# Moving the channel mix into the attention's block, batch by batch with the layer normalization

## What was changed

The function `channel_mix` is gone. Its instructions stand in the attention's block behind the last `add`, so there is no end of a block and no barrier between them and the normalization. ScalarE takes all 8 roots first; then each engine's loop goes by batches and holds the steps of the normalization and of the mix in turn. The banks 0 and 1 take the turned tiles and the key products by turns, so the turning of batch b+1 waits for the square of batch b-1. The arithmetic, tile sizes and counts of instructions on data stay. A switch `STAGES`, which was always at its full setting, is removed.

```diff
-def attention(core, g, rot, cm):
+def attention(core, g, rot, cm, out):
...
                 @block.tensor
...
+                    def mix_values(b):
+                        pe.wait_ge(d_ka, b + 1)
+                        if b >= 2:
+                            pe.wait_ge(d_rv, b - 1)
+                        for t in range(KT):
+                            mm = nc.tensor.matmul(bank(4 + b % 2)[:, t * P:(t + 1) * P], ka[:, b % 2, t * P:(t + 1) * P],
+                                                  wT[:, 2, :], start=True, stop=True)
+                        mm.then_inc(d_v, 1)
+
+                    def mix_inputs(b):
+                        pe.wait_ge(d_mx, 2 * b + 2)
+                        if b >= 2:
+                            pe.wait_ge(d_ka, b - 1)
+                            pe.wait_ge(d_sig, b - 1)
+                        nc.tensor.matmul(bank(b % 2), wT[:, 1, :], mix[:, b % 2, 1, :],
+                                         start=True, stop=True).then_inc(d_k, 1)
+                        for t in range(KT):
+                            mm = nc.tensor.matmul(bank(2 + b % 2)[:, t * P:(t + 1) * P],
+                                                  mix[:, b % 2, 0, t * P:(t + 1) * P], wT[:, 0, :], start=True, stop=True)
+                        mm.then_inc(d_r, 1)
...
+                    ln.turn(pe, 0)
                     for b in range(B):
-                        ln.turn(pe, b)
+                        if b + 1 < B:
+                            if b >= 1:
+                                pe.wait_ge(d_ka, b)
+                            ln.turn(pe, b + 1)
+                        mix_inputs(b)
+                        if b >= 1:
+                            mix_values(b - 1)
+                    mix_values(B - 1)
...
                 @block.gpsimd
...
+                    for b in range(B):
+                        pool.wait_ge(d_rv, b + 1)
+                        xb = g.x[:, b * KT:(b + 1) * KT, :].rearrange("p a c -> p (a c)")
+                        nc.gpsimd.tensor_tensor(xb, xb, rv[:, b % 2, :], ALU.add).then_inc(d_o, 1)
...
                 @block.scalar
...
+                    def mix_prev(b):
+                        act.wait_ge(ln.s_ev, b + 1)
+                        if b == 0:
+                            act.wait_ge(s_ya, B)
+                        for i in range(2):
+                            if b >= 1:
+                                act.wait_ge(d_mx, 2 * b - 1 + i)
+                            nc.scalar.activation(prev(i), xT[:, b, 0:T], ACT.Copy, scale=imu[:, i:i + 1]).then_inc(d_pv, 1)
...
+                    for b in range(B):
+                        ln.std(act, b)
                     for b in range(B + 2):
                         if b < B:
-                            ln.std(act, b)
+                            ln.normalize(act, b)
                         if 1 <= b <= B:
-                            ln.normalize(act, b - 1)
+                            ln.evacuate(act, b - 1)
+                            mix_prev(b - 1)
                         if b >= 2:
-                            ln.evacuate(act, b - 2)
+                            mix_evacuate(b - 2)
...
                 @block.vector
...
-                    for b in range(B):
+                    def mix_tokens(b):
+                        for i in range(2):
+                            dve.wait_ge(d_pv, 2 * b + i + 1)
+                            if b >= 2:
+                                dve.wait_ge((d_r, d_k)[i], b - 1)
+                            v.scalar_tensor_tensor(out=mix[:, b % 2, i, :], in0=xT[:, b, 1:1 + T], scalar=mu[:, i:i + 1],
+                                                   in1=prev(i), op0=ALU.mult, op1=ALU.add).then_inc(d_mx, 1)
+
+                    def square(b):
+                        dve.wait_ge(d_rel, b + 1)
...
+                    for b in range(2):
                         ln.scale(dve, b)
                         ln.normalize_dve(dve, b)
...
+                    for b in range(B):
+                        mix_tokens(b)
+                        if b + 2 < B:
+                            ln.scale(dve, b + 2)
+                            ln.normalize_dve(dve, b + 2)
                         if b >= 1:
-                            act_k(dve, b - 1)
+                            square(b - 1)
                         if b >= 2:
-                            gate(b - 2)
-                act_k(dve, B - 1)
-                gate(B - 2)
-                gate(B - 1)
+                            gate(b - 2)
+                    square(B - 1)
+                    gate(B - 2)
+                    gate(B - 1)
```

More of the change, by code:

```diff
@@ L1981, in attention @@
             NPAIR = B * KT
+            xT = g.xT
+            wT, mu, imu = cm.wT, cm.mu, cm.imu
+            mix = ab("D_mix", [P, 2, 2, T])
+            prev = lambda i: bank(6 + i)
+            rel, ka = ab("D_rel", [P, 2, T]), ab("D_ka", [P, 2, T])
+            r_, rv = ab("D_r", [P, 2, T]), ab("D_rv", [P, 2, T])
+            d_pv, d_mx, d_k, d_r, d_rel, d_ka, d_sig, d_v, d_rv, d_o = (
+                core.sem("D_" + n) for n in ("prev", "mixed", "k", "r", "relu", "kact", "sig", "v", "rv", "o"))
+            out_v = out.rearrange("b (t p) c -> b p t c", p=P)
             ln = Norm(core, g, "U_ln", (0, 1), dve_tiles=3)
@@ L1985, in attention, with _ @@
             with nc.Block() as block:
+                @block.sync
+                def _(sp):
+                    for b in range(B):
+                        sp.wait_ge(d_o, b + 1)
+                        sp.dma_start(out_v[b], g.x[:, b * KT:(b + 1) * KT, :]).then_inc(g.s_out, 16)
+                    sp.wait_ge(g.s_out, 16 * B)
                 @block.tensor
                 def _(pe):
+                    def mix_values(b):
[17 more added lines that the diff above has]
+                        mm.then_inc(d_r, 1)
                     def scores(p):
@@ L2089, in _, with mix_evacuate @@
                             nc.scalar.copy(dst, src).then_inc(s_pe1, 1)
+                    def mix_prev(b):
[6 more added lines that the diff above has]
+                            nc.scalar.activation(prev(i), xT[:, b, 0:T], ACT.Copy, scale=imu[:, i:i + 1]).then_inc(d_pv, 1)
+                    def mix_evacuate(b):
+                        act.wait_ge(d_k, b + 1)
+                        if b >= 2:
+                            act.wait_ge(d_ka, b - 1)
+                        nc.scalar.activation(rel[:, b % 2, :], bank(b % 2), ACT.Relu).then_inc(d_rel, 1)
+                        act.wait_ge(d_r, b + 1)
+                        if b >= 2:
+                            act.wait_ge(d_rv, b - 1)
+                        nc.scalar.activation(r_[:, b % 2, :], bank(2 + b % 2), ACT.Sigmoid).then_inc(d_sig, 1)
+                    for b in range(B):
+                        ln.std(act, b)
                     for b in range(B + 2):
                         if b < B:
-                            ln.std(act, b)
+                            ln.normalize(act, b)
                         if 1 <= b <= B:
-                            ln.normalize(act, b - 1)
+                            ln.evacuate(act, b - 1)
+                            mix_prev(b - 1)
                         if b >= 2:
-                            ln.evacuate(act, b - 2)
+                            mix_evacuate(b - 2)
                 @block.vector
@@ new lines, in square, with gate @@
+                    def square(b):
+                        dve.wait_ge(d_rel, b + 1)
+                        if b >= 2:
+                            dve.wait_ge(d_v, b - 1)
+                        v.tensor_tensor(ka[:, b % 2, :], rel[:, b % 2, :], bank(b % 2), ALU.mult).then_inc(d_ka, 1)
+                    def gate(b):
+                        dve.wait_ge(d_v, b + 1)
+                        dve.wait_ge(d_sig, b + 1)
+                        if b >= 2:
+                            dve.wait_ge(d_o, b - 1)
+                        v.tensor_tensor(rv[:, b % 2, :], r_[:, b % 2, :], bank(4 + b % 2), ALU.mult).then_inc(d_rv, 1)
@@ L2132, in _ @@
+                    for b in range(2):
                         ln.scale(dve, b)
                         ln.normalize_dve(dve, b)
[L2136 to L2201, removed]
-                        if b >= 1:
[L2203 to L2228, removed]
-                        if b >= 2:
[L2230 to L2233, removed]
-                        act_k(dve, b - 1)
-                    if b >= 2:
-                        gate(b - 2)
-                act_k(dve, B - 1)
-                gate(B - 2)
-                gate(B - 1)
[L2241 to L2246, removed]
@@ L2249 @@
+                    for b in range(B):
+                        mix_tokens(b)
+                        if b + 2 < B:
+                            ln.scale(dve, b + 2)
+                            ln.normalize_dve(dve, b + 2)
+                        if b >= 1:
+                            square(b - 1)
+                        if b >= 2:
```

(11 more changed lines are left out.)

## What the kernel has to compute

```python
x = x + _L1_attn_ref(_layernorm(x), ...)     # softmax attention, 2 heads, 512 keys
x = x + _L1_ffn_ref(_layernorm(x), W_r, W_k, W_v, mu_r, mu_k)

def _L1_ffn_ref(x, W_r, W_k, W_v, mu_r, mu_k):          # x is normalized here
    x_prev = concatenate([zeros((B, 1, C)), x[:, :-1, :]], axis=1)
    xr = mu_r * x + (1.0 - mu_r) * x_prev
    xk = mu_k * x + (1.0 - mu_k) * x_prev
    r = sigmoid(einsum('btc,dc->btd', xr, W_r))
    k = einsum('btc,dc->btd', xk, W_k)
    return r * einsum('btc,dc->btd', square(relu(k)), W_v)
```

## Where the time went without the edit

| what | before |
|---|---|
| time of 3 runs | 806.62 us (805.92 to 806.94) |
| profiled execution: its own time / its span | 803.37 us / 801.6 us |
| PE, DVE, ACT, POOL busy over the span | 652.2, 581.6, 360.1, 428.4 us |
| last evacuation of a turned bank begins | 769.13 us |
| first instruction of the channel mix (ACT L2204) | 770.64 us |
| last add on POOL (L2246, two together) | 796.45 us, 2.48 us long |
| granted TensorE clock, 755.0 to 770.6 us | 0.63 |
| granted TensorE clock, 770.6 to 777.9 us | 0.62 |
| four turned 128x128 tiles in the attention (PE L2005, at 745.18 us) | 0.63 us |

### One profiled run, no edit

One profiled execution on the slowest core, in us unless ns is written; L12 is line 12 of the kernel. 1 busy time (PEld: TensorE's weight loads), 2 busy tenths in 40 slices (PEclk: granted clock), 3 DMA queues, 4 the chain that ended last, 5 costly groups with the idle time before them and its releaser, 6 DMA issues. The chain is left out here.

```text
span 801.6 us, 12792 instructions
## 1 busy us (share of the span) xinstructions
PE 652.2 (81%) x3893; PEld 487.2 (61%) x3893; DVE 581.6 (73%) x2035; ACT 360.1 (45%) x769; POOL 428.4 (53%) x415
## 2 busy tenths in 40 slices
PE   3893964777677577779999799999769989999777
PEld 2341733575465366678565799999354546666556
DVE  4995799999999999972744444433694766767567
ACT  1784743243233323253323655554261166565485
POOL 2400666979989798941077033333403567676304
PEclk9998798899999888985999899999988999999969
DMA  4276490000000005000911500000400000000003
GB/s 123 45 161 135 75 163 0 1 1 1 1 27 1 27 1 146 27 27 2 290 50 51 140 24 25 25 24 28 112 1 11 0 1 1 2 1 2 1 1 105
DMA packets 52066, 37.28 MB, mean 47 GB/s; under 512 B 10656, under 2 KB 43584, under 8 KB 52000
## 3 DMA queue, kind: packets, MB, share of 16 engines
q1 hardware_dynamic: 49760, 31.87, 16.9%
q0 software_dynamic: 2240, 4.61, 1.8%
HBM read 16.11 MB, written 11.44 MB: 34 GB/s over the span
## 5 line engine op out<-in xcount | busy, mean ns | idle before, releaser
L998 ACT ACTIVATE B_P<-B_S,B_Gam 128x64 f32<-128x64 f32 x127 | 52.4, 413 | 150.2 <-DVE B_S L1279 149.7
L579 POOL TENSOR_TENSOR B_work<-B_S,q 128x1024 f32<-128x1024 f32 (+2 forms) x36 | 82.0, 2312 | 25.7 <-issue 24.2
L2051 POOL TENSOR_TENSOR U_p<-U_p,U_sum 128x512 f32<-128x512 f32 x64 | 65.2, 1042 | 32.4 <-DVE U_sum L2121 32.4
L1563 POOL DMA_INDIRECT expert_y<-X_xd,M_token x38 | 36.6, 962 | 84.5 <-ACT X_xd L1690 84.5
L698 PE MATMUL bank<-B_work,ident 128*128 128x128 f32 x448 | 63.5, 307 | 20.8 <-POOL B_work L579 20.7
L698 PEld LDWEIGHTS bank<-B_work,ident 128*128 128x128 f32 x448 | 60.4, 219 | 23.6 <-issue 16.7
L1841 DVE TENSOR_TENSOR X_eT<-X_sg,bank 128x512 f32<-128x512 f32 x38 | 26.1, 688 | 60.5 <-PE bank L1631 56.4
L1279 DVE TENSOR_REDUCE B_S<-B_P 128x32 f32<-128x160 f32 x254 | 67.7, 306 | 0.0
L1258 DVE TENSOR_REDUCE B_X<-xT_buf 128x16 f32<-128x144 f32 x256 | 64.3, 291 | 0.3 <-DVE xT_buf L1248 0.3
L2079 ACT ACTIVATE U_p<-bank,U_nmax 128x512 f32<-128x512 f32 x64 | 43.4, 683 | 38.6 <-DVE U_nmax L2116 38.6
L1266 DVE TENSOR_TENSOR B_P<-B_X,bank 128x128 f32<-128x128 f32 x254 | 60.0, 276 | 0.9 <-PE bank L682 0.9
(11 more groups left out here) (314 smaller groups left out, 1687.9 us busy)
## 6 DMA issues: line engine op xcount, KB each, us to landing
X_xd<-sorted_x SPq DMA_DIRECT2D x10, 258.0 KB, 5.2
sorted_x<-B_zero SPq DMA_DIRECT2D x1, 2560.0 KB, 18.1
A_x<-in_L_attn_hidden SPq DMA_DIRECT2D x8, 256.0 KB, 4.8
q<-A_proj SPq DMA_DIRECT2D x8, 256.0 KB, 3.3
x<-A_proj SPq DMA_DIRECT2D x8, 256.0 KB, 4.0
v<-A_proj SPq DMA_DIRECT2D x8, 256.0 KB, 4.6
expert_y<-B_zero SPq DMA_DIRECT2D x1, 2048.0 KB, 18.9
B_work<-v SPq DMA_DIRECT2D x32, 64.0 KB, 2.0
```

Source lines behind the costliest of these rows:

```text
L579: return eng.tensor_tensor(out, S[:, st + n0:st + n1, :, :].rearrange("p n v k -> p k n v"), bc(q4[:, :, m * NB + n0:m * NB + n1, i], 3, D ...
L998: nc.scalar.activation(P2[:, n % 2, :, :, C].rearrange("p v k -> p (v k)"), S[:, n % SR, :, :].rearrange("p v k -> p (v k)"), ACT.Copy, sc ...
L2051: nc.gpsimd.tensor_tensor(row, row, ssum[:, n:n + 1].to_broadcast([P, T]), ALU.mult).then_inc(s_nr, 1)
```

## On the chip

Slower: a run takes 0.74% more time than it did.

The kernel with the change takes 810.32 us (median of 12 runs, 806.49 to 813.99) against 804.52 us (12 runs, 801.69 to 806.94) for the kernel before: ratio 1.0074, 95% interval 1.0055 to 1.0093. It is 0.74% slower, about 5.8 us.

What follows compares the result with a forecast made beforehand. A closed loop of waits was taken to pace the last 43 us: first square near 769.2, four turns of 5.6 us and two of 4.2 to 800.0, then 7.8 more; some 7 us later, 814 us, range 809.5 to 819.

Steps and rivals of the forecast that it cites:

- The mix starts 9.2 us earlier: Front of the last 43 us: VectorE mixes batch 0 from 762.2 instead of 771.36, 9.2 us gained, barrier included.
- One turn of the loop takes 5.4 to 5.9 us, and 4.2 once nothing is left to normalize: Turning to square and back, with handovers: 5.4 to 5.9 us per batch, not 2.63; about 4.2 without normalization.
- the sum: First square near 769.2, then four turns of 5.6 us and two of 4.2: seventh square ends at 800.0.
- The last batch needs 7.8 us more after the seventh square: End of the span: products, relu, square, gate, add and store of the last batch take about 7.8 us more.
- The span ends some 7 us later, and the time is 814 us: Whole kernel: span ends near 808 to 809 instead of 801.6; 814 us predicted, 0.87 chance of slower.
- the terms: VectorE's part of one turn: two mixings 1.45 us, scale and normalization 1.24, square 0.68.
- TensorE's clock may stay low and make it longer yet: TensorE idles two fifths of each turn, so its clock may stay low, as at 0.63 in the normalization; no us given.
- The other side: the waits hide and VectorE runs without gaps, near 801 us: Strongest counter-case: VectorE's 30 us of work from 762.2 runs without gaps, about 801 us; chance of faster 0.08.

## Afterwards

### Why the prediction was right

**The main cause, outright.** The change makes the turning of batch b+1 wait for the square of batch b-1, because both use banks 0 and 1, and VectorE, which works in its order, does that square behind the mixing of batch b and the normalization of b+2. Turning, evacuation, shifted column, two mixings, normalization and square so form one ring, and each batch costs the sum of it: 5.27 us from square to square, where the pipeline before cost 2.65. Two runs show it, one by shortening the ring and one by opening it. With VectorE's square put ahead of its normalization, and nothing else changed, the ring stays closed but loses the normalization: squares came 4.10 us apart, 1.17 us less, which is what lay between the normalization's first instruction and the square with the change (781.09 to 782.26). The stretch from attention's last add to the end fell from 50.3 to 44.5 us (45.0 before the change), and the kernel was level with the one before (ratio 0.9992, 0.9966 to 1.0019). With a bank of their own for the turned tiles (the value products then have one in place of two), and VectorE's order as changed, squares came 3.69 us apart, the stretch fell to 42.8 us and the kernel was 0.3% faster than before (0.9968, 0.9943 to 0.9992).

**Point by point.**

- *The mix starts 9.2 us earlier.* Right: measured from VectorE's first reciprocal, batch 0 is mixed at 3.85 us instead of 12.98, 9.1 us. The barrier is the small part: with both parts in one block and nothing interleaved, the stretch fell by 1.0 us, from 45.0 to 44.0.
- *One turn of the loop takes 5.4 to 5.9 us, and 4.2 once nothing is left to normalize.* The loop and its terms were right, the size a little high: the seven squares before the last came 5.73, 5.27, 5.27, 5.27, 4.09 and 4.10 us apart, three of the four full turns just below the range. The seventh ended 40.2 us after the first reciprocal; the sum had 41.6.
- *The last batch needs 7.8 us more after the seventh square.* 0.5 us too little: 8.3 us were measured (796.40 to 804.7).
- *The span ends some 7 us later, and the time is 814 us.* The direction was right and 810.32 us lies in the range, 0.8 us above its lower end of 809.5; the growth was put too high. The stretch from attention's last add to the end grew by 5.3 us and the median by 5.8. The term that was mis-sized is the turn of the loop: 5.6 us were put in, with the turning between 0.7 and 1.12 us, and the four turns averaged 5.39 (21.54 us for four, 0.9 us less). The turning took 0.66 us in three of them, and VectorE's part (two mixings, normalization, square) 3.19 us (779.76 to 782.95) where the terms add up to 3.37. Of the 3.7 us between 814 and 810.32, some 2.1 have nothing to do with the mechanism: 814 is the 7 us put on the 806.62 us that three runs of the kernel before had given, and its twelve runs gave 804.52.
- *TensorE's clock may stay low and make it longer yet.* Only at the start. The granted clock was 0.53 from the first reciprocal to the end of the first square, near the lower of its two levels (1.2 and 2.4 GHz), but 0.86 over the five turns that follow, so at the upper level for most of them, although TensorE idled in every turn (busy 19.96 of 24.90 us). Four turned tiles took 1.11 us in the first turn and 0.66 in the next, which is nearly all by which the first turn was longer (5.73 against 5.27 us). Behind it the clock did not lengthen the turns: one with a granted clock of 0.68 took 5.26 us, and two with 1.00 took 5.27, with 0.66 us for the turning in all three.
- *The other side: the waits hide and VectorE runs without gaps, near 801 us.* That needs an open ring. The run with the tiles' own bank shows what it gives: VectorE without a wait in front of the mixings of four batches in a row and, over the kernel, 3.2 us less than before (801.4 us against 804.55), not the 5.6 us by which 801 lay below 806.62.

The Trainium skill's page "Perfetto Trace Analysis", in "Optimization Strategy", says that the same gap repeating on the engine that should be saturated can mean that there isn't enough SBUF or PSUM for the next tile to be allocated. The trace agrees in part: VectorE's gap of 1.5 us in front of the mixing came back in every turn (at 774.49, 779.76 and 785.03 us), and it went when the turned tiles had a bank to themselves. But it also fell to 0.32 us on the same banks, when only the order on VectorE was changed.

### What to carry to other kernels

Before two pipelines are woven into one, list what each shared buffer's release waits for, follow it through every engine's order until it comes back to the same buffer, and add up that ring: if the sum per batch is above the pace of the fullest engine before, an earlier start is paid back batch by batch (here 9.1 us gained at the front and, with the stretch 5.3 us longer in the end, 14.4 lost behind it). A cheap repair to try is to issue the releasing instruction ahead of work that can wait, as one exchange on VectorE did here (50.3 to 44.5 us). When a buffer is moved to open the ring, look at what its new place shares: with the shifted columns in SBUF instead of PSUM, a mixing beside GpSimd's add cost up to 1.76 us instead of 0.74.

Weaving has to pay for itself even with the ring open. The woven loop puts normalization and mix on VectorE, which then sets a pace of 3.69 us per batch, where the mix alone had 2.65, set by TensorE; and of the 9.1 us gained at the front 2.2 are left at the end (42.8 against 45.0 us). The same merge into one block with nothing woven gave 44.0 us and a ratio to the kernel before of 0.9984 (0.9954 to 1.0014), against 0.9968 (0.9943 to 0.9992) with the ring opened; the two intervals overlap, so it is not shown that weaving is worth anything beyond the merge.

### What the runs showed of the hardware

With the shifted columns in SBUF (the turned tiles in the two banks that this freed, 805.48 us), so that both tensor inputs of VectorE's mixing lay in SBUF, a mixing that met GpSimd's add took up to 1.76 us instead of 0.74, and the add 1.71 instead of 1.27. Without an add beside it the pair took 1.42 us, as with one input in PSUM (1.41). Mixings and add ran nearly one after the other: the two mixings (from 778.43) ended at 780.85, 0.55 us after the add (778.59, 1.71 us long) at 780.30, and the three together took 2.42 us where 1.42 and 1.27 add up to 2.69. With the columns in PSUM all 16 mixings took 0.740 to 0.749 us beside the same adds, which took at most 1.29. The Trainium skill's page "SBUF — State Buffer", in "Who interferes with whom", states that a VectorE instruction with two SBUF inputs contends with a GpSimd instruction that reads SBUF; the trace agrees with it, by those 1.76 and 0.74 us.

VectorE's records overlap when it has no gap: in the run where the turned tiles had a bank to themselves a gate followed its square after 0.60 us, and each is 0.68 us long. So the lengths of a batch in the timeline (1.40, 0.17, 0.16, 0.86, 0.68 and 0.68, together 3.95 us) overstate its real pace (3.69).
